# First edge-layer terms in three products with separate PSUM banks, copied by two engines

## The edit

v is one product into `act_bank`. u is made in two products: its first 32 columns, those that the first four tiles need, into `node_bank`, and the other 96 into the third tile of the PSUM ring. Each product has its own semaphore. ScalarE copies v and then the 96 columns, VectorE copies the 32 columns. GpSimd waits for the copies of v and of the 96 columns; VectorE and ScalarE wait for v and the 32 columns before they make the first tiles, and ScalarE's copy of the 96 columns stands ahead of its part of them. The products on zeros ahead go from eight to nine, those behind from seven to five.

```diff
-WARM_FIRST, WARM_NEXT = 8, 7
+WARM_FIRST, WARM_NEXT = 9, 5
...
-        first_ps = act_bank[:, 0:2 * N]
+        FEW = FIRST_Y * TJ
+        first_v_ps = act_bank[:, 0:N]
...
+        first_u_ps = node_bank[:, 0:FEW]
+        more_u_ps = z_ps[:, 2, 0, 0:N - FEW]
...
                 if pair == FIRST_Y // 2:
-                    pool.wait_ge(first_saved, 1)
+                    pool.wait_ge(first_v_saved, 1)
+                    pool.wait_ge(more_u_saved, 1)
...
-            act.wait_ge(vu_done, 1)
-            nc.scalar.activation(first_vu[:].rearrange("p s n -> p (s n)"), first_ps, ACT.Copy
-                                 ).then_inc(first_saved, 1)
-            act.wait_ge(first_saved, 1)
+            act.wait_ge(first_v_mm, 1)
+            nc.scalar.activation(first_vu[:, 0, :], first_v_ps, ACT.Copy).then_inc(first_v_saved, 1)
+            act.wait_ge(more_u_mm, 1)
+            nc.scalar.activation(first_vu[:, 1, FEW:N], more_u_ps, ACT.Copy).then_inc(more_u_saved, 1)
+            act.wait_ge(first_v_saved, 1)
+            act.wait_ge(first_u_saved, 1)
             first_y(0, ACT_FIRST)
...
-            dve.wait_ge(first_saved, 1)
+            dve.wait_ge(first_u_mm, 1)
+            nc.vector.tensor_scalar(first_vu[:, 1, 0:FEW], first_u_ps, 1.0, None, ALU.mult).then_inc(first_u_saved, 1)
+            dve.wait_ge(first_v_saved, 1)
+            dve.wait_ge(first_u_saved, 1)
...
-                nc.tensor.matmul(first_ps[:, 0:N], w_v, first_x, start=True, stop=True)
-                nc.tensor.matmul(first_ps[:, N:2 * N], w_u, first_x, start=True, stop=True).then_inc(vu_done, 1)
+                nc.tensor.matmul(first_v_ps, w_v, first_x, start=True, stop=True).then_inc(first_v_mm, 1)
+                nc.tensor.matmul(first_u_ps, w_u, first_x[:, 0:FEW], start=True, stop=True).then_inc(first_u_mm, 1)
+                nc.tensor.matmul(more_u_ps, w_u, first_x[:, FEW:N], start=True, stop=True).then_inc(more_u_mm, 1)
```

More of the change, by code:

```diff
@@ L123, in build_gnn @@
         vu_done = sem("vu_done")
-        first_saved = sem("first_saved")
+        first_v_mm = sem("first_v_mm")
+        first_u_mm = sem("first_u_mm")
+        more_u_mm = sem("more_u_mm")
+        first_v_saved = sem("first_v_saved")
+        first_u_saved = sem("first_u_saved")
+        more_u_saved = sem("more_u_saved")
         vu_saved = sem("vu_saved")
@@ L316, in save_vu @@
                 lo, hi = PARTS[part]
-                act.wait_ge(vu_done, part + 2)
+                act.wait_ge(vu_done, part + 1)
                 src = node_bank[:].rearrange("p (s b n) -> p s b n", s=2, b=2)[:, :, 0:hi - lo, :]
@@ L430, in _ @@
                     j = tile * TJ + n
-                    ins = nc.vector.tensor_scalar(y_ring[:, tile // 2, tile % 2 * TJ + n, :], first_ps[:, 0:N],
+                    ins = nc.vector.tensor_scalar(y_ring[:, tile // 2, tile % 2 * TJ + n, :], first_v_ps,
                                                   first_vu[:, 1, j:j + 1], 0.0, ALU.add, ALU.max)
```

## The program it belongs to

```python
# x: (64, 128, 64), adj: (64, 128, 128), hidden width 128
e_in      = concat([x[:, None, :, :], x[:, :, None, :]])     # every pair of nodes
node2edge = relu(e_in @ W_e1 + b_e1)                          # = relu(u[i] + v[j])
edge2edge = relu(node2edge @ W_e2 + b_e2)
out = einsum('bij,bijh->bjh', adj, edge2edge)
out = relu(out @ W_n1 + b_n1); out = relu(out @ W_n2 + b_n2)
out = concat([x, out]) @ W_out + b_out
result = layernorm(x + out)
```

## The kernel as it stood

| | before |
|---|---|
| time, median of 3 runs | 248.02 us |
| the profiled execution's own span (slowest core) | 245.8 us |
| spans of the 8 cores | 245.3 to 245.8 us |
| busy TensorE / VectorE / ScalarE / GpSimd | 239.0 / 234.9 / 234.1 / 223.9 us |
| GpSimd's share of the chain that ended last | 71% |
| ScalarE's share of that chain | 19% |
| mean granted TensorE clock, both dies | 0.995 |

### Its profile

The page is one execution under the profiler, slowest core; times in us unless marked ns, Lnnn a source line. Parts: engine busy times, 40 slices in busy tenths (PEclk is TensorE's granted clock), DMA queues, the critical chain, the costliest instruction groups (busy, mean ns, idle before and its releaser), DMA issues.

```text
span 245.8 us, 3885 instructions; the slowest of 8 cores (245.3 to 245.8 us)
## 1 busy us (share of the span) xinstructions
PE 239.0 (97%) x613; PEld 112.0 (46%) x613; DVE 234.9 (96%) x1318; ACT 234.1 (95%) x917; POOL 223.9 (91%) x77
## 2 busy tenths in 40 slices
PE   7999999999999999999999999999999999999982
PEld 5444444444444454544444445444444445444441
DVE  2999999999999989999999999999999999999993
ACT  5899999999999999999999999999999999999992
POOL 2999599999999999999999999999999999999500
PEclk9999999999999999999999999999999999999997
DMA  4999999999999999999999999999999999982000
GB/s 110 290 310 343 359 327 340 344 343 323 352 333 312 315 383 317 312 268 270 321 335 273 298 285 323 312 299 293 272 317 309 298 306 319 299 273 83 17 0 11
DMA packets 12475, 68.78 MB, mean 280 GB/s; under 512 B 2395, under 2 KB 3746, under 8 KB 4770
## 3 DMA queue, kind: packets, MB, share of 16 engines
q1 hardware_dynamic: 12450, 68.53, 88.0%
HBM read 68.26 MB, written 0.26 MB: 279 GB/s over the span
## 4 chain that ended last, share of the span: by engine, by line
POOL 71%; ACT 19%; issue 7%; DMA 1%; DVE 1%; PE 1%; POOLq 0%; ACTq 0%
POOL y_ring L289 70%; ACT prod L338 9%; ACT y_ring L328 8%; DMA first_pack<-pack 1%; POOL agg L273 1%; ACT node L368 1%; ACT squares L377 0%; PE act_bank L514 0%; DVE y_out L493 0%; ACT node_bank L382 0%; ACT vu L319 0%; PE act_bank L584 0%; DVE std L482 0%; PE act_bank L515 0%; ACT agg L344 0%
## 5 line engine op out<-in xcount | busy, mean ns | idle before, releaser
L550 PE MATMUL z_ps<-y_ring,edge_sb 128*128 128x512 f32 x510 | 223.7, 595 | 0.0
L289 POOL TENSOR_TENSOR y_ring<-vu 128x2048 f32<-128x2048 f32 x56 | 200.1, 3603 | 2.5 <-ACT vu L319 2.5
L463 DVE SCALAR_TENSOR_TENSOR prod<-z_ps,neg_b_e,adj_wide 128x256 f32<-128x256 f32 x392 | 167.9, 479 | 1.9 <-issue 1.6
L550 PEld LDWEIGHTS z_ps<-y_ring,edge_sb 128*128 128x128 f32 x510 | 96.1, 191 | 115.8 <-issue 91.5
L328 ACT ACTIVATE y_ring<-y_ring 128x2048 f32<-128x2048 f32 x62 | 122.0, 1967 | 4.0 <-POOL y_ring L289 2.6
L338 ACT ACTIVATE prod<-prod 128x128 f32<-128x128 f32 x392 | 107.7, 385 | 0.0
L338 ACT ACTIVATION_READ_ACCUMULATOR prod<-prod 128x1 f32 x392 | 83.8, 248 | 0.0
L463 DVE SCALAR_TENSOR_TENSOR z_ps<-z_ps,neg_b_e,adj_wide 128x128 f32<-128x128 f32 x240 | 74.8, 354 | 0.0
L463 DVE DVE_READ_ACCUMULATOR z_ps<-z_ps,neg_b_e,adj_wide 128x1 f32 x240 | 33.7, 141 | 0.0
L463 DVE DVE_READ_ACCUMULATOR prod<-z_ps,neg_b_e,adj_wide 128x1 f32 x392 | 32.2, 82 | 0.0
L289 POOL TENSOR_TENSOR y_ring<-first_vu 128x2048 f32<-128x2048 f32 x6 | 21.4, 3609 | 4.4 <-ACT first_vu L386 4.4
(11 more groups left out here) (65 smaller groups left out, 44.2 us busy)
## 6 DMA issues: line engine op xcount, KB each, us to landing
adj_wide<-adj_t SPq DMA_DIRECT2D x40, 1024.0 KB, 32.2
adj_wide<-adj_rows SPq DMA_DIRECT2D x20, 1024.0 KB, 27.5
adj_wide<-adj_first SPq DMA_DIRECT2D x8, 512.0 KB, 10.4
adj_nat<-adj_n SPq DMA_DIRECT2D x3, 128.0 KB, 32.9
x_sb<-x_ones SPq DMA_DIRECT2D x3, 65.0 KB
out<-y_out SPq DMA_DIRECT2D x3, 64.0 KB, 32.1
node_sb<-node_pack SPq DMA_DIRECT2D x1, 161.0 KB, 27.3
adj_nat<-adj_n SPq DMA_DIRECT2D x2, 64.0 KB, 29.2
```

The lines of the kernel that those rows point to most:

```text
L289: nc.gpsimd.tensor_tensor(y, each_v, each_u, ALU.add).then_inc(y_sum, 1)
L463: ins = nc.vector.scalar_tensor_tensor(out=prod[:, tile % P_RING, n:last + 1, :] if paired(tile, n) else e, in0=e, scalar=neg_b_e2[:], in1 ...
L550: nc.tensor.matmul(rows(z), w_e2, rows(y), start=True, stop=True).then_inc(z_ready, 1)
```

## A guess before measuring

GpSimd's row of additions was taken to bound the kernel, so its start 0.25 us later was added to 248.02 us and written as 248.25 us. The forecast was 248.2 us, range 247.6 to 248.9.

## On the chip

The edit hardly moved the run time (+0.13%).

The changed kernel takes 248.27 us against 247.88 us for the kernel before, medians of 22 runs each on the same chip; the ratio is 1.0013 with a 95% interval of 1.0007 to 1.0019. That is 0.32 us (0.0013 times 247.88), small but clear of zero. The medians are of all runs; the ratio and its interval leave out the slow ones, in which one die ran at a lower granted clock, such as one of 297.67 us.

What follows compares the result with a forecast made beforehand.

Steps and rivals of the forecast that it cites:

- The sum written there: Whole kernel: the earlier time 248.02 us plus GpSimd's start 0.25 us later, written as 248.25 us.
- two more passes with a weight load each: TensorE's products of u: four passes instead of two, about 0.2 us apart, last product's end at 4.77 instead of 4.37 us.
- the copy 0.13 us shorter: ScalarE's copy before GpSimd's start: 96 columns instead of 256, about 0.26 us against 0.39.
- The rival: TensorE's passes of u paced by columns: GpSimd starts some 0.13 us earlier, 247.9 us; no chance of its own given.
- The ninth product on zeros: TensorE ahead of the real products: costs 0 to 0.1 us where the pack lands early.
- The other engines: First tiles: VectorE may start 0.2 us earlier, ScalarE 0.25 us later; neither paces GpSimd.
- The step that missed: From start to end of the kernel: the end moves as GpSimd's start does, about 0.25 us later.
- The way to 250 us: TensorE idle after five products on zeros: clock falls, first tiles take twice their time, some 2 us; chance of slower 0.15.

## Afterwards

### Why the prediction was right, and where a step of it missed

The forecast was 248.2 us, 0.25 us over before and within 0.3%; the changed kernel took 248.27 us, ratio 1.0013 (1.0007 to 1.0019). The sum written there, 248.02 + 0.25, makes 248.27 and not 248.25, and it stands on a median of three runs; 22 runs of the kernel before give 247.88. So the shift is what can be compared: 0.25 us forecast, 0.32 measured.

- **Main cause: GpSimd starts later, because it now waits for a third product.** GpSimd's first addition moved from 1.72 to 2.03 us after the first product. The three products and their copies alone, with the old counts of products on zeros, took 248.26 us against 247.94, ratio 1.0012 (1.0000 to 1.0023), as much as the whole change. That GpSimd's start passes through to the end was shown by an extra addition of 1.21 us ahead of GpSimd's first one: five of eight cores ended 1.20 to 1.23 us later against GpSimd's former start, and the kernel took 1.19 us more. The median span of the fastest of the eight cores is 245.4 us before and 245.7 us in the changed kernel.
- **The terms of the sum.** The prediction had two more passes with a weight load each, hence the last product 0.4 us later, the copy 0.13 us shorter, GpSimd 0.25 us later. Measured: u's products took 0.80 instead of 0.44 us (0.36 more), the copy 0.25 instead of 0.39 us (0.14 less), and 0.07 us more passed between the copy's end and GpSimd's start. Together that is 0.29 us, beside the 0.31 read from the starts. The remaining 0.02 us lies between the product's end and the copy. The rival, that the passes take their time by columns, so that three products end when two did and GpSimd starts 0.13 us earlier, did not occur: the two passes with 32 columns held the next product's weight loads back by 0.43 us, as long as the two with 128 columns did before (0.42); with 96 columns it was 0.37. The ninth product on zeros, put at 0 to 0.1 us where the pack lands early, cost GpSimd nothing: it started 2.03 to 2.04 us after v's first weight load on all eight cores.
- **The other engines.** VectorE's first tiles came 0.28 us earlier (0.2 was forecast), ScalarE's 0.10 us later (0.25 was forecast). VectorE's start moved no end: on the cores with an early clock the span stayed 240.75 to 240.80 us behind GpSimd's start, and so it did (240.74 to 240.79 on three cores) when the 96-column product stood second and VectorE started 0.43 us later.
- **The step that missed** is the one that made GpSimd's start the whole story: what the change does to the end is what it does to that start. It held on five of eight cores of the profiled execution. On two others TensorE's clock rose at 10.51 and 10.64 us, against 8.70 at the latest in the profiled execution of before; they ended 0.5 us later than their GpSimd start asks and were the slowest, up to 246.7 us. On the eighth core GpSimd set the pace, but the last products met a clock that had fallen at 241.20 us, which cost 0.3 us. With the clock that late, mending GpSimd alone gave nothing: with the 96-column product moved ahead, so that GpSimd started about 1.6 us after the first product, the time stayed at 248.24 us, ratio 1.0013. With that order and seven products behind again it was 248.01 us, ratio 1.0005 (0.9995 to 1.0014). So the closeness of the forecast is in part luck: a core ends at the later of two moments, taking away either delay alone gave nothing back (ratios 1.0012 and 1.0013), and the prediction had one of the two.
- **The way to 250 us** was feared as a fall of the clock in a gap after five products. What came was no fall but a later rise. In the kernel before, too, the clock was still low when the first product with `W_e2` started (5.31 to 5.79 us, against rises at 5.39 to 8.70), so there was no full clock to lose. The later rise cost about 0.5 us on a core, not 2, because it only counts once TensorE falls behind the pace that GpSimd's additions set.

The latest rise, counted from the first product, goes with the products on zeros behind: 6.48 us at most on 32 cores with seven (the kernel before and three variants), 7.57 us on 24 cores with five, of which six lie above 6.48, and 8.63 us on 8 cores with none. The kernels with five behind all have nine ahead, so the two counts were not told apart. Nine and five products on zeros with the two products of before took 248.08 us against 247.94, ratio 1.0004 (0.9993 to 1.0015): their own share was not resolved.

### What to carry to other kernels

When several engines are busy to within a few per cent, ask of each core which of them sets its end; here it was, but for what the last products lost to a fallen clock, the later of two moments: GpSimd's start plus 240.78 us, and 238.37 us plus the mean of the moments of TensorE's first product with `W_e2` and of its clock's rise. Mending GpSimd's alone gave nothing. If a product is split so that consumers can start early, the part that the engine on the long chain waits for goes first: in third place it cost GpSimd 0.31 us, in second it gained 0.11 us over before. Products that keep TensorE busy ahead of the real work are not spare: without the seven behind, the kernel before took 248.76 us against 247.94. Their number is tried together with the change around them.

### What the runs showed of the hardware

- The clock's rise differs by microseconds between cores that run the same program: 5.39 to 8.70 us before, 7.04 to 10.64 us after. In the profiled execution of the changed kernel the two cores with the latest rise were the slowest. The Trainium skill, "TensorE: Matmul & The Clock Gate", Part 1, puts the penalty of the ramp at less than 1% of a typical kernel's span; the trace agrees, as 0.5 of 246 us is 0.2%, yet that is more than the change itself.
- The profile's row of granted clock shows full speed from the first slice on, though the passes stand 0.85 us apart until the rise. The spacing of the passes shows the level where the record has not begun.
- The clock also falls again near the end. In the run with the two products of before and nine and five on zeros, two cores whose clock fell at 240.4 to 240.5 us ended 0.45 and 0.63 us later than their GpSimd start asks. On 25 of the 64 profiled cores at least two passes started after the fall; from the last product with `W_e2` to the end these took 7.57 to 8.00 us (one 9.49), and the 37 cores with no pass after the fall 7.40 to 7.53 (one 7.89).
- Of the 64 cores of the eight profiled executions 32 end within 0.06 us of the later of the two moments of the section before (with 1.21 us added where GpSimd was held back). Counted to the end of the last product with `W_e2` and not to the end of the span, both moments less 7.45 us, it is 52. So most of what is left over comes after the last product with `W_e2`.
- Four cores lie over 0.5 us above the later moment. One of them, 0.63 us, had its clock fall before 240.6 us. Two, 0.85 and 2.05 us, had VectorE wait for transfers of `adj` at 217 to 224 us (0.5 and 0.7 us; 0.4 and 1.2 us). The last, 0.59 us, has its excess ahead of the last product with `W_e2` and stays open.
